# Attention beside a LoRA feed-forward block on one core: the inner loop's slots taken two at a time

## The chip, the cores and the metric

The kernel runs on one core of a Trainium2 chip. The metric is the device time of one execution in microseconds (us). The kernel before takes 565.59 us (median of three runs, 563.45 to 569.52). One further execution, taken by the hardware profiler, took 563.88 us; its instructions span 562.1 us.

## What is computed

Four sequences of 512 tokens, 128 channels. A layer norm, then two branches that are added to the input:

```python
x = L0_attn_inputs                         # (4, 512, 128)
xn = _layernorm(x, axis=-1)
x = x + attn(xn) + ffn(xn)

# attn: 16 query heads in 4 groups, one key/value head per group, 64 wide
q = rope(rms_norm(xn @ Wq.T)); k = rope(rms_norm(xn @ Wk.T)); v = xn @ Wv.T
scores = einsum('bhqd,bhkd->bhqk', q, k)
out = einsum('bhqk,bhkd->bhqd', softmax(scores), v) @ Wo.T

# ffn: three blocks, each y = linear(gelu(layernorm(linear(h)))), h = y + h
# linear = dequantised weights + low-rank term + bias
```

## The kernel before

The kernel is written engine by engine, with an order laid down by hand and semaphores between the engines. Work comes in 16 **groups** (4 sequences times 4 head groups), `n = 4*b + g`. A group is 16 **slots**: four heads times four key tiles of 128. Group 0 has a loop of its own, which the change leaves alone. Groups 1 to 15 run through `body(b, g)` of each engine.

In the rest of the document W is a wide TensorE matmul (512 or 384 columns, in the split fp32r form), p one of the narrow probability-times-value matmuls (65 columns, fp32), t one 128-column transpose, r the transpose of the row of maxima.

What TensorE does in slot `s` of group `n` (lines of the kernel before):

- `score_tile` (L768, L769): two W into `score_ps[s % 2]`. It waits until ScalarE's exponential of slot `s - 2` has freed the bank (`exp_done`).
- `max_tile` (L723): one W into `max_ps[s % 2]`, a score tile of the next group, from which VectorE takes the row maxima (`reduce_max`, L1021). It waits for the maximum of the tile two before (`max_done`). Without it the softmax would have no shift; the shift enters the score matmul L769 as a 65th row.
- `pv_tile` (L782): four fp32 matmuls, which the trace shows as eight, for the head whose exponentials were done in the four slots before.
- `scratch_work`: whatever `SCRATCH[s]` names. It uses one of two banks `scratch_ps`, in turn; a use waits until the use two before it has been read (`scratch_free`).

`SCRATCH` gives a full group this work: slot 0 r ("maxrow" 1), 1 "ffn1" (eight narrow fp32 matmuls, L899), 2 and 3 "turn" (four t each, L696), 4 to 7 "proj" (three W of 384 columns each, L702 to L704), 8 "ffn_turn" (four t), 9 r ("maxrow" 0), 10 and 11 "out_turn" (four t each), 12 "turn" (four t), 13 "out" (six W, L803 to L805), 14 "ffn2" (two 512-column fp32 passes, L910), 15 nothing or four t ("xn_turn" or "final"). Late groups lack some: "proj" stops after group 12, "turn" after group 13, and the feed-forward work is absent in groups 7, 11 and 15. Groups 1, 2, 4, 8, 12 and 15 have four t in slot 15. Group 1 has its r in slot 5 and none in slot 0.

The other engines follow slot by slot. ScalarE: `exp(n, s)` (L558), then the copies of that slot's scratch work; for a "turn" these are two copies of 64x512 (`round_hi`, L538). VectorE: at every fourth slot `normalise` (L1028, L1030), then `reduce_max`, then the slot's scratch work; for a "turn" one subtraction (`k_lo`, L1009) or two (`q_split`, L1014), the last of which frees the bank. GpSimd rotates and scales queries and keys for three groups ahead (`rotate`).

The maxima run one group ahead, `(n + 1) * 16 + s`. Group 1 starts three tiles behind and catches up: in the slots of `MAX_TWICE_1` it does two maximum tiles.

Of the kernel before, what the change touches and what calls it, by code (L numbers as in the profile page):

```python
# [40 lines left out]
SLOTS = 16  # L41
# [6 lines left out]

ROW_1_SLOT = 5
MAX_DONE_0 = 13  # L50
MAX_TWICE_1 = (5, 6, 7)
MAX_HI = 3


# [39 lines left out]
def max_tiles(b, g, s):  # L94

    n = b * GROUPS + g
    if n == 1:
        twice = sum(t < s for t in MAX_TWICE_1)
        first = n * SLOTS + MAX_DONE_0 + s + twice
        tiles = [first, first + 1] if s in MAX_TWICE_1 else [first]  # L100
    else:
        tiles = [(n + 1) * SLOTS + s]
    return [(i // SLOTS, i % SLOTS) for i in tiles if i < B * GROUPS * SLOTS]
# [16 lines left out]
def attention_ffn(nc, x, w_proj, wo, norm_w, qweights, scales, bias_rows, columns, lora_a, lora_b_t, tables,  # L120
                  identity, out):
    with ExitStack() as ctx:
# [171 lines left out]
        def uses_at(b, g, s):  # L294

            return plan.get((b, g, s), [])
# [224 lines left out]
        def _(act):  # L521
# [30 lines left out]
            def exp(n, s):  # L552

                j = n * SLOTS + s
                if s % NT == 0:
                    wait(act, pv_full, n * HG + s // NT - 1)
                act.wait_ge(score_full, j + 1)
                nc.scalar.activation(probs[s // NT % 2][:, s % NT, :], score_ps[s % 2][:],  # L558
                                     ACT.Exp).then_inc(exp_done, 1)
# [33 lines left out]
            def body(b, g):  # L593
                n = b * GROUPS + g
                for s in range(SLOTS):
                    exp(n, s)
                    if b == 0 and g < B - 1 and s == 13:
                        normalise_x(g + 1)
                    if g == 0 and s == 0:
                        copy_h0(b)  # L600
                    if g == 1 and s == 0 and b < B - 1:
                        if b == 0:
                            read(act, early["xn_turn", 1])
                        nc.scalar.activation(xn_hi[:], xn_t[:, (b + 1) * L:(b + 2) * L], ACT.Copy).then_inc(xn_hi_ready, 1)
                    if b == 0 and g == 1 and s == 4:
                        act.wait_ge(w_o_in, 16)
                        nc.scalar.activation(w_o_hi[:], w_o, ACT.Copy).then_inc(w_o_hi_ready, 1)
                    for what, arg, u in uses_at(b, g, s):
                        if what == "proj":
                            copy_raw(u, (g + 3) % GROUPS, arg)  # L610
                        elif what == "turn":
                            round_hi(u, (g + 2) % GROUPS, arg)
                        elif what == "maxrow":
                            copy_max(u, n if arg else n + 1, arg)
                        elif what == "out_turn":
                            round_o(u, arg)
                        elif what == "ffn_turn":
                            f = block_of(b, g)
                            nc.scalar.activation(act_t, full(act, u)[:], ACT.Gelu, bias=bet[:, f:f + 1],
                                                 scale=gam[:, f:f + 1]).then_inc(scratch_free[u.bank], 1)  # L620
                        elif what == "xn_turn":
                            copy(u, xn_t[:, arg * L:(arg + 1) * L], ALL)
                        elif what == "out" and g == 1:
                            copy(u, y_t[:], ALL)
# [3 lines left out]
            u = early["xn_turn", 0]  # L628
# [7 lines left out]
            for t in range(NT):  # L636
                u = early["proj", 0, t]
# [48 lines left out]
        def _(pe):  # L686
# [228 lines left out]

            def body(b, g):
                n = b * GROUPS + g
                for s in range(SLOTS):
                    score_tile(n, g, s)
                    tiles = max_tiles(b, g, s)  # L920
                    for m, tile in tiles[0:1]:
                        max_tile(m, tile)
                    hd = s // NT - 1
                    if hd >= 0:
                        pv_tile(n * HG + hd, g, hd, s % NT)
                    else:
                        pv_tile(n * HG - 1, (g + 3) % GROUPS, HG - 1, s % NT)
                    for m, tile in tiles[1:]:
                        max_tile(m, tile)
                    for what, arg, u in uses_at(b, g, s):  # L930
                        scratch_work(b, g, what, arg, u)

            batches(body)

# [44 lines left out]
        def _(dve):  # L979
# [38 lines left out]
            def reduce_max(m, s):  # L1018
                slot = m % GROUPS
                dve.wait_ge(max_full, m * SLOTS + s + 1)  # L1020
                nc.vector.tensor_reduce(neg_max[slot][:, s:s + 1], max_ps[s % 2][:], AX.X, ALU.max,  # L1021
                                        negate=True).then_inc(max_done, 1)
# [177 lines left out]
            def body(b, g):  # L1200
                n = b * GROUPS + g
                f = block_of(b, g)
                for s in range(SLOTS):
                    if s % NT == 0:
                        hd = s // NT - 2
                        normalise(n * HG + hd, hd % HG, g % 2 if hd >= 0 else (g + 1) % 2)
                    for m, tile in max_tiles(b, g, s):
                        reduce_max(m, tile)
                    if g == 1 and s == 0 and b < B - 1:
                        split_xn(b + 1, xn_t[:, (b + 1) * L:(b + 2) * L])  # L1210
                    if b == 0 and g == 1 and s == 7:
# [93 lines left out]
```

## Time and profile before

| | |
|---|---|
| median of three runs | 565.59 us |
| the profiled execution, span within it | 563.88 us, 562.1 us |
| TensorE matmul busy | 545.5 us, 97% |
| TensorE weight loads busy | 490.1 us, 87% |
| VectorE busy | 382.5 us, 68% |
| ScalarE busy | 323.5 us, 58% |
| GpSimd busy | 284.2 us, 51% |
| granted TensorE clock, mean | 0.996 |

"Busy" is the time in which an engine has an instruction under way. Matmuls are pipelined, so the bar of one runs over the start of the next: what a matmul costs is the distance from its start to the next one's start, and not its own length. The profile's group lines give busy time, mean length, and the idle time ahead of the group.

### The profile page before, as it was taken

What the parts mean: (1) busy time and instruction counts of PE and PEld (TensorE: products, weight loads), DVE (VectorE), ACT (ScalarE), POOL (GpSimd) and SP (SyncE); (2) the same over time, 40 slices, a digit from 0 to 9 for tenths busy, and PEclk for the clock granted to TensorE, in tenths of its full rate; (3) what the DMA queues carried; (4) which work ended last, traced back from release to release, by engine and by line L of the source; (5) the groups of instructions that cost most, each with busy time, mean ns of one, the idle gap of its engine ahead of it and who ended that gap; (6) DMA issues with size and microseconds to landing.
All of it is one profiled execution on the core that took longest, in us unless ns stands there. A gap on an engine that the chain in (4) does not pass through costs nothing.

```text
span 562.1 us, 9765 instructions
## 1 busy us (share of the span) xinstructions
PE 545.5 (97%) x3708; PEld 490.1 (87%) x3708; DVE 382.5 (68%) x780; ACT 323.5 (58%) x624; POOL 284.2 (51%) x172
## 2 busy tenths in 40 slices
PE   3799999999999999999999999999999999999998
PEld 2567889898999989899899989999899998889897
DVE  6985897677766776766666677666667766665423
ACT  4657557576575737557554755757465564636341
POOL 4799918648093562918457390845729093000000
PEclk9989999999999999999999999999999999999999
DMA  7021210100010000100001000100001010010000
GB/s 210 19 59 39 57 37 2 21 20 19 20 37 21 3 19 20 39 21 13 17 11 39 20 20 20 20 25 15 20 19 39 20 21 17 3 39 1 21 1 19
DMA packets 11166, 15.25 MB, mean 27 GB/s; under 512 B 1424, under 2 KB 8368, under 8 KB 11120
## 3 DMA queue, kind: packets, MB, share of 16 engines
q1 hardware_dynamic: 11120, 14.63, 11.3%
q8 instruction: 30, 0.49, 0.4%
q14 instruction: 16, 0.13, 0.1%
HBM read 5.05 MB, written 1.05 MB: 11 GB/s over the span
## 4 chain that ended last, share of the span: by engine, by line
PE 93%; DVE 3%; ACT 2%; issue 1%; DMA 0%; POOL 0%; DVEq 0%; POOLq 0%
PE pv_ps L782 37%; PE score_ps L768 11%; PE score_ps L769 10%; PE max_ps L723 10%; PE scratch_ps L696 8%; PE scratch_ps L702 2%; PE scratch_ps L899 2%; PE scratch_ps L910 2%; PE scratch_ps L704 2%; PE scratch_ps L703 2%; PE scratch_ps L803 1%; PE scratch_ps L804 1%; PE scratch_ps L805 1%; PE max_ps L731 1%; PE score_ps L811 1%
## 5 line engine op out<-in xcount | busy, mean ns | idle before, releaser
L782 PEld LDWEIGHTS pv_ps<-v_one,probs 128*128 128x128 f32 x2016 | 264.0, 191 | 22.2 <-issue 1.3
L782 PE MATMUL pv_ps<-v_one,probs 128*128 128x65 f32 x2016 | 252.5, 268 | 0.0
L1021 DVE TENSOR_REDUCE neg_max<-max_ps 128x1 f32<-128x512 f32 x256 | 173.1, 685 | 70.6 <-PE max_ps L723 64.8
L558 ACT ACTIVATE probs<-score_ps 128x512 f32<-128x512 f32 x256 | 152.3, 595 | 118.8 <-PE score_ps L769 114.9
L768 PE MATMUL score_ps<-q_split,k_hi 128*128 128x512 f32 x256 | 121.0, 472 | 0.0
L769 PE MATMUL score_ps<-q_hi,k_lo 65*128 65x512 f32 x256 | 101.3, 396 | 0.0
L723 PE MATMUL max_ps<-k_hi,q_split 128*128 128x512 f32 x237 | 94.4, 401 | 0.9 <-DVE neg_max L1021 0.8
L463 POOL TENSOR_TENSOR rotated<-raw 128x1280 f32<-128x1280 f32 x12 | 28.3, 2361 | 108.5 <-ACT v_one L524 108.5
L1014 DVE TENSOR_TENSOR q_split<-scratch_ps,q_hi 64x512 fp32r<-64x512 f32 x62 | 42.7, 689 | 19.8 <-ACT q_hi L538 19.3
L723 PEld LDWEIGHTS max_ps<-k_hi,q_split 128*128 128x128 f32 x237 | 44.7, 190 | 12.1 <-DVE neg_max L1021 2.3
L471 POOL TENSOR_TENSOR rms_rs<-sum_eps,minus_half 128x20 f32<-128x20 f32 x15 | 53.2, 3544 | 1.2
L768 PEld LDWEIGHTS score_ps<-q_split,k_hi 128*128 128x128 f32 x256 | 48.8, 191 | 4.9 <-issue 3.9
L527 ACT ACTIVATE raw<-scratch_ps 128x320 f32<-128x320 f32 x64 | 27.9, 436 | 42.7 <-PE scratch_ps L704 42.7
L769 PEld LDWEIGHTS score_ps<-q_hi,k_lo 65*128 65x128 f32 x256 | 49.0, 191 | 3.7 <-issue 2.9
L465 POOL TENSOR_TENSOR crossed<-raw,sin_w 128x640 f32<-128x640 f32 x30 | 46.2, 1562 | 1.5 <-DVE rotated L1102 1.5
L538 ACT ACTIVATE q_hi<-scratch_ps 64x512 fp32r<-64x512 f32 x60 | 35.6, 593 | 14.9 <-PE scratch_ps L696 12.5
L469 POOL TENSOR_TENSOR rotated<-raw,cos_w 128x1280 f32<-128x1280 f32 x15 | 43.8, 2920 | 0.0
L472 POOL TENSOR_TENSOR rotated<-rotated,crossed 128x1280 f32<-128x1280 f32 x15 | 43.7, 2913 | 0.0
L481 POOL TENSOR_TENSOR f_var<-f_mv,ln_eps 128x4 f32<-128x4 f32 x12 | 2.4, 203 | 78.2 <-DVE f_mv L1181 78.2
L475 POOL TENSOR_TENSOR rotated<-rotated,rms_rs 128x1280 f32<-128x1280 f32 x15 | 35.0, 2334 | 1.2
L1046 DVE TENSOR_TENSOR o_lo<-scratch_ps,o_hi 128x512 fp32r<-128x512 f32 x31 | 21.3, 688 | 17.8 <-ACT o_hi L542 17.8
L696 PE MATMUL scratch_ps<-ident,rotated 128*128 128x128 f32 x188 | 28.4, 274 | 2.5 <-DVE rotated L1102 1.3
(136 smaller groups left out, 667.6 us busy)
## 6 DMA issues: line engine op xcount, KB each, us to landing
q_split<-q_hi SPq DMA_DIRECT2D x32, 256.0 KB, 3.0
out_tok<-x SPq DMA_DIRECT2D x5, 256.0 KB, 3.3
out<-out_tok SPq DMA_DIRECT2D x3, 256.0 KB, 3.6
xn_t<-w_proj SPq DMA_DIRECT2D x1, 576.0 KB, 5.9
h<-x SPq DMA_DIRECT2D x2, 256.0 KB, 3.2
o_tok<-wo SPq DMA_DIRECT2D x1, 512.0 KB, 3.4
q_hi<-max_row SPq DMA_DIRECT2D x31, 4.0 KB
o_tok<-qweights SPq DMA_DIRECT2D x1, 384.0 KB, 5.3
```

What stands on the lines that cost most here:

```text
L465: nc.gpsimd.tensor_tensor(halves(crossed[:])[:, :, :, s, :], halves(r[:])[:, :, :, 1 - s, :], halves(sin_w[:])[:, :, :, s, :], ALU.mult).t ...
L469: nc.gpsimd.tensor_tensor(dst[:], r[:], cos_w[:], ALU.mult).then_inc(pool_step, 1)
L471: nc.gpsimd.tensor_tensor(rms_rs[:], sum_eps[:], minus_half[:], ALU.pow).then_inc(pool_step, 1)
L472: nc.gpsimd.tensor_tensor(dst[:], dst[:], crossed[:], ALU.add).then_inc(pool_step, 1)
L558: nc.scalar.activation(probs[s // NT % 2][:, s % NT, :], score_ps[s % 2][:], ACT.Exp).then_inc(exp_done, 1)
L696: last = nc.tensor.transpose(ps[:, c * P:(c + 1) * P], tiles(c), ident[:])
L723: nc.tensor.matmul(max_ps[s % 2][:], q_split[slot][:, s // NT, (s % NT) * P:(s % NT + 1) * P], k_hi[slot][:], start=True, stop=True).then_ ...
L768: nc.tensor.matmul(score_ps[s % 2][:], k_hi[g][:, keys], q_split[g][:, hd, :], start=True, stop=False)
L769: nc.tensor.matmul(score_ps[s % 2][:], k_lo[g][0:65, keys], q_hi[g][0:65, hd, :], start=False, stop=True).then_inc(score_full, 1)
L782: last = nc.tensor.matmul(pv_ps[hd % 2][:, c * 65:(c + 1) * 65], probs[hd % 2][:, kc, c * P:(c + 1) * P], v_one[slot][:, kc, :], start=(kc ...
L1014: last = nc.vector.tensor_tensor(q_split[slot][64:128, head, :], ps[64 * k:64 * k + 64, :], q_hi[slot][0:64, head, :].bitcast(F32), ALU.su ...
L1021: nc.vector.tensor_reduce(neg_max[slot][:, s:s + 1], max_ps[s % 2][:], AX.X, ALU.max, negate=True).then_inc(max_done, 1)
```

## The change

Three things change in `body`, in groups 1 to 15 alone. TensorE takes the slots in rounds of two: four score W, both maximum tiles, both slots' scratch work, then both `pv_tile` calls (a third maximum tile, in group 1, stands between these two). ScalarE does both exponentials of a round ahead of the copies of both slots. VectorE does both maxima ahead of the other work of both slots. Since only pairs count now, `MAX_TWICE_1` becomes (3, 5, 7), one double slot per round.

```diff
-MAX_TWICE_1 = (5, 6, 7)
+MAX_TWICE_1 = (3, 5, 7)
...
                 for s in range(SLOTS):
-                    exp(n, s)
+                    if s % 2 == 0:
+                        exp(n, s)
+                        exp(n, s + 1)
...
-                for s in range(SLOTS):
-                    score_tile(n, g, s)
-                    tiles = max_tiles(b, g, s)
-                    for m, tile in tiles[0:1]:
-                        max_tile(m, tile)
+
+                def pv(s):
                     hd = s // NT - 1
                     if hd >= 0:
                         pv_tile(n * HG + hd, g, hd, s % NT)
                     else:
                         pv_tile(n * HG - 1, (g + 3) % GROUPS, HG - 1, s % NT)
-                    for m, tile in tiles[1:]:
+
+                for first in range(0, SLOTS, 2):
+                    both = (first, first + 1)
+                    for s in both:
+                        score_tile(n, g, s)
+                    tiles = [tile for s in both for tile in max_tiles(b, g, s)]
+                    for m, tile in tiles[0:2]:
                         max_tile(m, tile)
-                    for what, arg, u in uses_at(b, g, s):
-                        scratch_work(b, g, what, arg, u)
+                    for s in both:
+                        for what, arg, u in uses_at(b, g, s):
+                            scratch_work(b, g, what, arg, u)
+                    pv(first)
+                    for m, tile in tiles[2:]:
+                        max_tile(m, tile)
+                    pv(first + 1)
...
-                    for m, tile in max_tiles(b, g, s):
-                        reduce_max(m, tile)
+                    if s % 2 == 0:
+                        for m, tile in max_tiles(b, g, s) + max_tiles(b, g, s + 1):
+                            reduce_max(m, tile)
```

TensorE in group 4 before, the end of slot 2 (its two score matmuls stand just above), slot 3 and the start of slot 4. A row is a line, an operation, its result and operands and the size; a pv matmul that the trace shows twice stands here once.

```order
L723 MATMUL max_ps0<-k_hi1,q_split1 128x512
L782 MATMUL pv_ps1<-v_one3,probs1 128x65 x4
L696 MATMUL scratch_ps1<-ident,rotated0 128x128 x4
L768 MATMUL score_ps1<-q_split0,k_hi0 128x512
L769 MATMUL score_ps1<-q_hi0,k_lo0 128x512
L723 MATMUL max_ps1<-k_hi1,q_split1 128x512
L782 MATMUL pv_ps1<-v_one3,probs1 128x65 x4
L696 MATMUL scratch_ps0<-ident,rotated0 128x128 x4
L768 MATMUL score_ps0<-q_split0,k_hi0 128x512
L769 MATMUL score_ps0<-q_hi0,k_lo0 128x512
L723 MATMUL max_ps0<-k_hi1,q_split1 128x512
```

The same place after the change, from the second maximum tile of round (2, 3) to the first proj matmul of round (4, 5):

```order
L725 MATMUL max_ps1<-k_hi1,q_split1 128x512
L698 MATMUL scratch_ps1<-ident,rotated0 128x128 x4
L698 MATMUL scratch_ps0<-ident,rotated0 128x128 x4
L784 MATMUL pv_ps1<-v_one3,probs1 128x65 x8
L770 MATMUL score_ps0<-q_split0,k_hi0 128x512
L771 MATMUL score_ps0<-q_hi0,k_lo0 128x512
L770 MATMUL score_ps1<-q_split0,k_hi0 128x512
L771 MATMUL score_ps1<-q_hi0,k_lo0 128x512
L725 MATMUL max_ps0<-k_hi1,q_split1 128x512
L725 MATMUL max_ps1<-k_hi1,q_split1 128x512
L704 MATMUL scratch_ps1<-w_hi,xn_hi 128x384
```

The transposes stood last in their slots, between pv and the next score matmul; now both sets stand between the maximum tiles and pv, and a pv matmul is what comes ahead of the next score matmul.

ScalarE at the same place of group 4 before, slots 2 to 4 (`k_hi2` and `q_hi2` are the copies of the two "turn" slots):

```order
L558 ACTIVATE probs0<-score_ps0 128x512 [waits score_full]
L538 ACTIVATE k_hi2<-scratch_ps1 64x512 [waits scratch_full1]
L538 ACTIVATE k_hi2<-scratch_ps1 64x512
L558 ACTIVATE probs0<-score_ps1 128x512 [waits score_full]
L538 ACTIVATE q_hi2<-scratch_ps0 64x512 [waits scratch_full0]
L538 ACTIVATE q_hi2<-scratch_ps0 64x512
```

And after the change:

```order
L558 ACTIVATE probs0<-score_ps0 128x512 [waits score_full]
L558 ACTIVATE probs0<-score_ps1 128x512 [waits score_full]
L538 ACTIVATE k_hi2<-scratch_ps1 64x512 [waits scratch_full1]
L538 ACTIVATE k_hi2<-scratch_ps1 64x512
L538 ACTIVATE q_hi2<-scratch_ps0 64x512 [waits scratch_full0]
L538 ACTIVATE q_hi2<-scratch_ps0 64x512
```

The second exponential has moved ahead of the first slot's copies, and the four copies now stand in one row. VectorE's `q_split2` work (L1014 before, L1024 after), which waits for the last of these copies, keeps its place behind `k_lo2`; only the maximum between the two has moved ahead of both.

## Rows read from the trace of the kernel before

**Rows 1.** Page, parts 1, 2: busy time and share by engine; granted clock by slice

```profile
PE 545.5 (97%) x3708; PEld 490.1 (87%) x3708; DVE 382.5 (68%) x780; ACT 323.5 (58%) x624; POOL 284.2 (51%) x172
...
PEclk9989999999999999999999999999999999999999
```

**Rows 2.** Waits of TensorE by the maxima: total us, times, longest

```profile
PE max_ps L723 <- DVE neg_max L1021: 0.8, 2, 0.4
```

**Rows 3.** Page, part 5, groups: busy us, mean ns of one, idle before

```profile
L782 PE MATMUL pv_ps<-v_one,probs 128*128 128x65 f32 x2016 | 252.5, 268 | 0.0
...
L696 PE MATMUL scratch_ps<-ident,rotated 128*128 128x128 f32 x188 | 28.4, 274 | 2.5 <-DVE rotated L1102 1.3
```

**Rows 4.** Timeline, TensorE, a plain slot: start, us, line, work, count

```profile
505.08 0.48 PE L768 MATMUL score_ps<-q_split,k_hi 128*128 128x512 f32 x1
505.39 0.39 PE L769 MATMUL score_ps<-q_hi,k_lo 65*128 65x512 f32 x1
505.63 0.39 PE L723 MATMUL max_ps<-k_hi,q_split 128*128 128x512 f32 x1
505.86 1.00 PE L782 MATMUL pv_ps<-v_one,probs 128*128 128x65 f32 x8
506.67 0.47 PE L768 MATMUL score_ps<-q_split,k_hi 128*128 128x512 f32 x1
```

**Rows 5.** Timeline, TensorE, epilogue: four transposes and sixteen pv matmuls

```profile
552.21 0.60 PE L696 MATMUL scratch_ps<-ident,o_tok 128*128 128x128 f32 x4
552.64 1.90 PE L944 MATMUL pv_ps<-v_one,probs 128*128 128x65 f32 x16
```

**Rows 6.** Timeline, TensorE, end of the second "turn" slot of group 6

```profile
245.22 0.61 PE L696 MATMUL scratch_ps<-ident,rotated 128*128 128x128 f32 x4
245.58 0.48 PE L768 MATMUL score_ps<-q_split,k_hi 128*128 128x512 f32 x1
245.90 0.40 PE L769 MATMUL score_ps<-q_hi,k_lo 65*128 65x512 f32 x1
```

**Rows 7.** Timeline, TensorE weight load behind the pv run of rows 4

```profile
506.64 0.19 PEld L768 LDWEIGHTS score_ps<-q_split,k_hi 128*128 128x128 f32 x1
```

**Rows 8.** Timeline, TensorE weight load behind the transposes of rows 6

```profile
245.56 0.19 PEld L768 LDWEIGHTS score_ps<-q_split,k_hi 128*128 128x128 f32 x1
```

**Rows 9.** Timeline, TensorE, group 6, end of a slot with r

```profile
257.63 0.27 PE L748 MATMUL scratch_ps<-ident,neg_max 128*8 128x128 f32 x1
257.66 0.48 PE L768 MATMUL score_ps<-q_split,k_hi 128*128 128x512 f32 x1
257.98 0.40 PE L769 MATMUL score_ps<-q_hi,k_lo 65*128 65x512 f32 x1
```

**Rows 10.** Timeline, ScalarE, group 6, copies of both "turn" slots

```profile
243.89 1.21 ACT L538 ACTIVATE k_hi<-scratch_ps 64x512 fp32r<-64x512 f32 x2 [0.92 <-PE scratch_ps L696]
245.12 0.60 ACT L558 ACTIVATE probs<-score_ps 128x512 f32<-128x512 f32 x1
245.86 1.21 ACT L538 ACTIVATE q_hi<-scratch_ps 64x512 fp32r<-64x512 f32 x2
```

**Rows 11.** Timeline, VectorE, group 6, the subtractions of the second "turn"

```profile
247.18 1.39 DVE L1014 TENSOR_TENSOR q_split<-scratch_ps,q_hi 64x512 fp32r<-64x512 f32 x2 [0.56 <-ACT q_hi L538]
```

**Rows 12.** Timeline, TensorE, group 6, end of a "proj" slot

```profile
249.73 0.34 PE L704 MATMUL scratch_ps<-w_hi,xn_lo 128*128 128x384 f32 x1
249.90 0.39 PE L768 MATMUL score_ps<-q_split,k_hi 128*128 128x512 f32 x1
```

**Rows 13.** Timeline, TensorE, group 13, the second wait of rows 2

```profile
477.57 0.40 PE L769 MATMUL score_ps<-q_hi,k_lo 65*128 65x512 f32 x1
478.37 0.50 PE L723 MATMUL max_ps<-k_hi,q_split 128*128 128x512 f32 x1 [0.41 <-DVE neg_max L1021]
478.71 0.55 PE L782 MATMUL pv_ps<-v_one,probs 128*128 128x65 f32 x4
```

**Rows 14.** Timeline, GpSimd: the end of a rotation, ahead of group 6

```profile
237.34 2.33 POOL L475 TENSOR_TENSOR rotated<-rotated,rms_rs 128x1280 f32<-128x1280 f32 x1
```

## The prediction

> **What bounds the kernel now.** I read the busy shares first. TensorE has a matmul under way in 97% of the span, the others in 51% to 68%, and its clock is granted at 90% or more (the upper level, 2.4 GHz) from the fourth of 40 slices on [rows 1]. Bars of matmuls overlap, so 97% alone proves little. The waits say more: in groups 1 to 15 the matmuls themselves wait twice for a maximum, 0.8 us together [rows 2], and for no exponential. So the loop runs at the sum of TensorE's own steps, and a new order is worth what it does to these steps and to waits.
>
> A step is the distance between two starts. The plain slot [rows 4], three W and eight p, takes 506.67 - 505.08 = 1.59 us. Its W follow each other at 0.23 us (505.39, 505.63, 505.86), except that the step from the first is 0.31, since that one's start is recorded before its weights are in. A p's own bar is some 0.27 us long [rows 3]. The last of eight p therefore starts at 505.86 + 1.00 - 0.275 = 506.585: seven steps in 0.725 us. The sixteen p of the epilogue [rows 5] take fifteen steps in 1.90 - 0.275 = 1.625 us. The eight extra steps are 0.90, so a p costs 0.1125 us, and the first step of a run is only 0.725 - 6 x 0.1125 = 0.05 us, since that p found its weights loaded under the wide matmul before it.
>
> Now add up: 3 x 0.233 + 8 x 0.1125 = 1.60 us, which is the slot. **No switching cost is left over.** The 0.08 us that the first W behind a run of p pays (0.31 against 0.23) is given back by the short first step of the next run. Halving the number of switches loses both.
>
> **The change, part by part.**
>
> *Plain and "proj" slots.* The same W and p in longer runs: 12 W steps and 16 p steps stay what they were. In "proj" slots three W of 0.17 us each are added [rows 12], before and after. I take 0.
>
> *Slots that end in a transpose.* Here the order does matter. Behind p, the load for the next W starts 0.055 us after the last p has started (506.64 against 506.585) [rows 7], and the second score matmul starts 0.40 us after that p (0.085 + 0.31) [rows 4]. Behind t, whose bar is 0.274 [rows 3], the last t starts at 245.22 + 0.61 - 0.274 = 245.556, the load at 245.56 at once [rows 8], and the second score matmul at 245.90, 0.34 us later [rows 6]. An r gives the same: 257.63 to 257.98 is 0.35 [rows 9]. So each slot that ends in t or r is 0.05 us shorter than its matmuls' sum, because the long transpose covers a load that p leaves bare. After the change p ends every round, and this is lost. Lost exits, from the slot table: seven in a full group (slots 0, 2, 3, 8, 9, 10, 11; the one of 12 stays, as "out" follows it within the round), one more where slot 15 has transposes. Group 1 has slot 5 instead of slot 0. By groups 1 to 15: 8+8+7+8+7+7+6+8+7+7+6+8+7+5+3 = 102, and 102 x 0.05 = **+5.1 us**.
>
> *"ffn1" and "ffn2".* These 24 fp32 blocks ended their slots too. Nothing I show isolates them; the bound is 0 below and the same 0.05 each above, +1.2. I take a quarter, **+0.3**, as ffn1 is made of paired passes like p.
>
> *The scratch banks.* Two uses now follow at once, each bank is wanted back one round later, and both uses are served one after the other. The tight pair is "turn" (2, 3) ahead of "proj" (4, 5). Before, the second "turn" ends with a t at 245.556; its copies start 0.30 later (245.86) [rows 10]; its two subtractions end at 247.18 + 1.39 = 248.57 [rows 11], 3.01 us after that t. After, ScalarE has the k_hi pair just before it. That pair starts 0.31 after its own last t, which is 0.44 (four steps of 0.11) ahead of the second's, and takes 1.23. So q_hi begins 1.23 + 0.31 - 0.44 = 1.10 us after the last t, 0.80 later than before, and the bank is free 3.01 + 0.80 = 3.81 us after it. When is it wanted? A round (2, 3) is twice a turn slot (1.98, which is 1.60 + 4 x 0.11 less 0.05) plus the lost 0.1, so 4.06 us. Its last t starts 0.31 + 5 x 0.233 + 7 x 0.11 = 2.24 us after its start. The second proj's weights load 0.31 + 5 x 0.233 + 2 x 0.17 = 1.82 us into the next round. That is 4.06 - 2.24 + 1.82 = 3.64 us after the t: late by 0.17, some 0.2 with the wake-up. This happens in groups 1 to 12, **+2.4 us**. Bounds: 0, if one of the starts is 0.2 off, and 0.5 each (+6) if VectorE comes late as well. Queued behind this wait is all of TensorE's stream, nothing shorter.
>
> *Waits that vanish.* In group 13 a maximum tile waits for VectorE: it starts 0.80 after L769 where 0.23 is usual, and the next step is 0.34, not 0.23 [rows 13], 0.68 us in all. The other wait of [rows 2], near 81 us, is in group 1's three double slots in a row; spread out, it should go too. Together **-1.3**. In group 1, however, VectorE waits for a third maximum before it splits a "turn"; I add **+0.2**.
>
> *What stays covered.* The exponential of a slot, 0.6 us, has a whole round before its bank is wanted. GpSimd's rotation ends at 237.34 + 2.33 = 239.67 [rows 14], 3.5 us ahead of the first t of the "turn" slots, and its input comes sooner than before; if that cover went, the turn and everything behind it would wait. The DMA that places a row of maxima has half a group.
>
> Sum: 5.1 + 0.3 + 2.4 + 0.2 - 1.3 = **+6.7 us**. On the profiled execution, 563.88 us, this gives 570.6; that execution is 1.7 us under the median of 565.59, on which the sum gives 572.3. I forecast 571.5.
>
> **A rule weighed.** The weight load behind p starts 0.055 us after p does [rows 7], though its data were ready long before; so only one load is ever ahead here. The Trainium skill, "TensorE: Matmul & The Clock Gate", section on the array's architectural detail, says that TensorE's queue can pull weight loads ahead of matmuls in flight. If it did so past a run of p, no exit would be bare and the 102 exits would cost nothing: that is rival B below. The same page's section on LDWEIGHTS puts a load at its columns over 1.2, 107 ns for 128 columns; an estimate by that page makes p a load-bound step, and the trace's 0.1125 us agrees.
>
> **The rivals.**
>
> *A, waits don't come.* The bank is free in time: 5.1 + 0.3 - 1.3 = +4.1, 568.0 to 569.7. For it: the margin missed is 0.17 us out of 3.6. Against: each part of the chain is a row. Chance 0.17.
>
> *B, the loads are hidden.* Exits cost nothing, the bank wait stays: +1.3, 565.2 to 566.9. Against: rows 7 and 8 show the difference. Chance 0.10.
>
> *C, faster.* The 0.08 us at every run's end is a real cost of going from p to W and the short first step a matter of how starts are recorded. There are 120 switches fewer: 120 x 0.08 = 9.6 us saved, less 1.3 net of the waits, so 555.6 to 557.3. It decides if more than half of the 0.08 is real. Against: 1.60 us from parts equals the slot, so nothing is left for it. Chance 0.07.
>
> *D, VectorE's bunched work holds up more.* Round (10, 11) has two maxima, a sum of squares and two subtractions, and "out" in slot 13 waits for both; the ffn rounds hold a table load on ScalarE twice. I find about 0.3 us to spare there. If that is gone, another 0.5 us in each of the 12 groups, and the turn wait grows to 0.4: 6 + 2.4 = 8.4 on top of 6.7, +15, so 579 to 581. Chance 0.11.
>
> The forecast has 0.55.
>
> **How the numbers follow.** The forecast's own bounds are +4.5 (no more than half the bank wait) to +10, 568 to 576. To hold 8 in 10 the range takes in A and the upper part of B and the near edge of D: 565.5 to 577.5. One per cent, 5.7 us, is about what a measurement of this kernel can tell from no change. C alone is faster by more: 0.07. Within 1% are A, B and a fifth of the forecast: 0.17 + 0.10 + 0.11 = 0.38. The rest is slower: 0.55.
>
> **What would show it.** In the changed profile a round without scratch work should take 3.18 us, twice the plain slot, and round (2, 3) 4.06 us rather than 2 x 1.98. The step from the last p to the second score matmul should be 0.40 in every round. The first matmul of the second "proj" in round (4, 5) should show a wait for q_split, near 0.2 us, in twelve groups; its absence means A. The waits of the maximum tiles should be gone. If a plain round is clearly under 3.18, C holds and the forecast's sign is wrong; if TensorE idles ahead of "out", D.

## The result, and the profile after

The changed kernel takes 578.75 us, the median of four executions (574.57 to 583.63). The kernel before takes 565.62 us (563.45 to 569.52). The ratio is 1.021, with a 95% interval of 1.0158 to 1.0262: slower, though the interval leaves open whether by a full 2%. Two of the four executions ran some 8 us longer (582.27 and 583.63) at a mean granted clock of 0.98, while the other two (575.23, the profiled one, and 574.57) ran at 1.00; so the traces are compared by their own times, 563.88 us before and 575.23 us after, a difference of 11.35 us. The forecast was +6.7.

From the page of the changed kernel, its span, busy shares and the group of the p:

```profile
span 573.4 us, 9765 instructions
...
PE 554.3 (97%) x3708; PEld 489.7 (85%) x3708; DVE 380.2 (66%) x780; ACT 315.4 (55%) x624; POOL 284.2 (50%) x172
...
L784 PE MATMUL pv_ps<-v_one,probs 128*128 128x65 f32 x2016 | 240.3, 272 | 0.0
```

TensorE still has 97% of a longer span. A p's bar is 272 ns, 268 before [rows 3]. Nothing here says where 11 us went; steps and waits do. From here on I compare the stretch from the first score matmul of group 1 to the end, which leaves group 0 out. Its two rows, before and after (from and to, length; busy time and count of TensorE, weight loads, VectorE, ScalarE, GpSimd; granted clock; DMA share, GB/s):

```profile
68.92:562.10 493.18, 489.59 (x3424) 447.94 (x3423) 330.10 (x676) 283.04 (x535) 227.22 (x130) 1.00 0.09 20
```

```profile
68.89:573.43 504.54, 499.20 (x3424) 448.58 (x3423) 327.05 (x676) 275.35 (x535) 228.26 (x130) 1.00 0.09 20
```

The clock is 1.00 in both. The stretch grew by 11.36 us, so the whole difference lies in it.

**The waits** of TensorE in that stretch, after the change (total us, times, longest):

```profile
PE scratch_ps L901 <- ACT h L582: 2.1, 3, 0.7
PE scratch_ps L750 <- ACT v_one L524: 0.3, 1, 0.3
PE scratch_ps L704 <- DVE q_split L1024: 0.2, 1, 0.2
```

No maximum tile waits any more [rows 2]. A wait for `h` stands there that the forecast did not have. The forecast's wait for `q_split` is named once only, in group 1; in groups 2 to 12 it is shorter and shows as a step that is too long. It has to be read from the timeline.

**The rounds.** The length of a round is the distance between the starts of its first score matmul and the next round's. Timeline of TensorE after, group 6, round (2, 3) and the head of round (4, 5):

```profile
246.13 0.48 PE L770 MATMUL score_ps<-q_split,k_hi 128*128 128x512 f32 x1
...
247.62 1.04 PE L698 MATMUL scratch_ps<-ident,rotated 128*128 128x128 f32 x8
248.49 1.90 PE L784 MATMUL pv_ps<-v_one,probs 128*128 128x65 f32 x16
250.20 0.47 PE L770 MATMUL score_ps<-q_split,k_hi 128*128 128x512 f32 x1
250.51 0.39 PE L771 MATMUL score_ps<-q_hi,k_lo 65*128 65x512 f32 x1
...
252.03 0.33 PE L706 MATMUL scratch_ps<-w_hi,xn_lo 128*128 128x384 f32 x1
252.34 0.41 PE L704 MATMUL scratch_ps<-w_hi,xn_hi 128*128 128x384 f32 x1
252.59 0.33 PE L705 MATMUL scratch_ps<-w_lo,xn_hi 128*128 128x384 f32 x1
```

Round (2, 3) takes 250.20 - 246.13 = 4.07 us, 4.06 in most groups; rounds with no scratch work take 3.18 or 3.19. The last p starts at 248.49 + 1.90 - 0.275 = 250.115 and the second score matmul 0.395 later. All three are the forecast's numbers. Then the second proj starts 0.31 behind L706, where 0.17 is usual, and the step that follows is 0.25 instead of 0.17: 0.22 us lost. Its cause, on ScalarE and VectorE, and the weight load of the second proj:

```profile
248.26 1.21 ACT L538 ACTIVATE k_hi<-scratch_ps 64x512 fp32r<-64x512 f32 x2 [0.30 <-PE scratch_ps L698]
249.49 1.21 ACT L538 ACTIVATE q_hi<-scratch_ps 64x512 fp32r<-64x512 f32 x2
```

```profile
250.80 1.39 DVE L1024 TENSOR_TENSOR q_split<-scratch_ps,q_hi 64x512 fp32r<-64x512 f32 x2 [0.54 <-ACT q_hi L538]
```

```profile
252.31 0.19 PEld L704 LDWEIGHTS scratch_ps<-w_hi,xn_hi 128*128 128x128 f32 x1 [0.26 <-issue]
```

The last t starts at 247.62 + 1.04 - 0.275 = 248.385, and the bank is free at 250.80 + 1.39 = 252.19, 3.81 us later, as worked out ahead. The weights of the second proj load only after that, at 252.31.

**The new wait.** TensorE and ScalarE after, in round (0, 1) of group 4, where a new sequence begins and ScalarE copies `h`, the input of "ffn1":

```profile
174.39 0.27 PE L750 MATMUL scratch_ps<-ident,neg_max 128*8 128x128 f32 x1
175.37 1.16 PE L901 MATMUL scratch_ps<-w_ffn,h 128*128 128x128 f32 x8 [0.70 <-ACT h L582]
```

```profile
173.71 1.08 ACT L558 ACTIVATE probs<-score_ps 128x512 f32<-128x512 f32 x2 [3.03 <-PE score_ps L771]
174.68 0.63 ACT L582 ACTIVATE h<-xn_t 128x512 f32<-128x512 f32 x1
```

And before, at the same place, ScalarE and TensorE's "ffn1":

```profile
171.64 0.60 ACT L558 ACTIVATE probs<-score_ps 128x512 f32<-128x512 f32 x1 [1.06 <-PE score_ps L769]
172.13 0.62 ACT L582 ACTIVATE h<-xn_t 128x512 f32<-128x512 f32 x1
```

```profile
174.09 1.11 PE L899 MATMUL scratch_ps<-w_ffn,h 128*128 128x128 f32 x8
```

Before, the copy ran beside slot 0's pv and was over at 172.75, while "ffn1" first ran at 174.09. Now it stands behind both exponentials, and "ffn1" comes right after r, ahead of pv: it wants `h` at 174.5 and gets it at 175.31. These rounds take 5.17 us in groups 4, 8 and 12, against 4.18 elsewhere: three times 0.99 us.

### The profile page after: what moved, and what is told of

The parts are those of the page before. It is cut to its first block, busy times and chain, and to the rows that moved or that the text cites. A ratio compares the mean times of both kernels' runs of the same rounds, so it can differ in the third digit from the quotient of the medians.

```text
span 573.4 us, 9765 instructions
## 1 busy us (share of the span) xinstructions
PE 554.3 (97%) x3708; PEld 489.7 (85%) x3708; DVE 380.2 (66%) x780; ACT 315.4 (55%) x624; POOL 284.2 (50%) x172
## 4 chain that ended last, share of the span: by engine, by line
PE 92%; ACT 3%; DVE 2%; DMA 2%; issue 1%; SPq 0%; ACTq 0%; DVEq 0%
PE pv_ps L784 38%; PE score_ps L770 12%; PE score_ps L771 10%; PE max_ps L725 9%; PE scratch_ps L698 7%; PE scratch_ps L901 2%; PE scratch_ps L704 2%; PE scratch_ps L912 2%; PE scratch_ps L705 2%; PE scratch_ps L706 2%; DMA xn_t<-w_proj 1%; PE scratch_ps L805 1%; PE scratch_ps L807 1%; PE scratch_ps L806 1%; PE max_ps L733 1%; ACT probs L558 1%
## 5 line engine op out<-in xcount | busy, mean ns | idle before, releaser
L558 ACT ACTIVATE probs<-score_ps 128x512 f32<-128x512 f32 x256 | 139.9, 595 | 210.3 <-PE score_ps L771 209.9
L784 PEld LDWEIGHTS pv_ps<-v_one,probs 128*128 128x128 f32 x2016 | 240.3, 192 | 8.6 <-issue 4.7
L784 PE MATMUL pv_ps<-v_one,probs 128*128 128x65 f32 x2016 | 240.3, 272 | 0.0
L1031 DVE TENSOR_REDUCE neg_max<-max_ps 128x1 f32<-128x512 f32 x256 | 164.8, 685 | 97.8 <-PE max_ps L725 94.9
L770 PE MATMUL score_ps<-q_split,k_hi 128*128 128x512 f32 x256 | 112.6, 440 | 0.5 <-DMA q_hi<-max_first 0.5
L725 PE MATMUL max_ps<-k_hi,q_split 128*128 128x512 f32 x237 | 75.6, 398 | 0.0
L1024 DVE TENSOR_TENSOR q_split<-scratch_ps,q_hi 64x512 fp32r<-64x512 f32 x62 | 42.8, 690 | 15.1 <-ACT q_hi L538 14.5
L1038 DVE RECIPROCAL inv_sum<-pv_ps 128x4 f32<-128x4 f32 x63 | 11.3, 180 | 41.9 <-PE pv_ps L784 41.3
L698 PEld LDWEIGHTS scratch_ps<-ident,rotated 128*128 128x128 f32 x188 | 22.3, 141 | 7.4 <-issue 1.9
```

The lines of the kernel that those rows point to most:

```text
L698: last = nc.tensor.transpose(ps[:, c * P:(c + 1) * P], tiles(c), ident[:])
L725: nc.tensor.matmul(max_ps[s % 2][:], q_split[slot][:, s // NT, (s % NT) * P:(s % NT + 1) * P], k_hi[slot][:], start=True, stop=True).then_ ...
L770: nc.tensor.matmul(score_ps[s % 2][:], k_hi[g][:, keys], q_split[g][:, hd, :], start=True, stop=False)
L784: last = nc.tensor.matmul(pv_ps[hd % 2][:, c * 65:(c + 1) * 65], probs[hd % 2][:, kc, c * P:(c + 1) * P], v_one[slot][:, kc, :], start=(kc ...
L1024: last = nc.vector.tensor_tensor(q_split[slot][64:128, head, :], ps[64 * k:64 * k + 64, :], q_hi[slot][0:64, head, :].bitcast(F32), ALU.su ...
```

## The experiments

The theory: three losses that add up, the lost exits, the bank wait in round (4, 5), and the late copy of `h`. An exit is what follows the last p of a run, and a lost exit is one where a p and no longer a t or r stands ahead of the next W, so that the load of that W is no longer covered. Rivals: B (loads of the next score matmul hidden), C (switches between long and short matmuls cost time), D (VectorE's bunched work), and that pairing on TensorE alone, or on the other engines alone, does it all. "Changed kernel" and "kernel before" name what each edit is made to; the last column is the stretch defined above.

The ratio is to executions of the kernel before that were taken together with the experiment.

| experiment | made to | us | ratio to before, 95% | stretch, us |
|---|---|---|---|---|
| kernel before | | 565.62 | | 493.18 |
| changed kernel | | 578.75 | 1.021 (1.0158 to 1.0262) | 504.54 |
| copy of h first | changed | 572.45 | 1.0132 (1.0102 to 1.0161) | 501.64 |
| that, and one round mended | changed | 569.12, one execution | | 498.42 |
| slots, scratch work first | before | 571.71 | 1.0128 (1.0059 to 1.0198) | 498.08 |
| pv between the scratch works | changed | 571.24 | 1.0118 (1.0059 to 1.0177) | 497.12 |
| scratch work last | changed | 577.41 | 1.0223 (1.0199 to 1.0247) | 505.06 |
| rounds on TensorE alone | changed | 603.95, one execution | | 534.18 |
| rounds on the others alone | before | 574.34, one execution | | 501.94 |
| transposes woven into pv, slots | before | 553.64 | 0.9797 (0.9736 to 0.9857) | 483.08 |
| the same, spread double slots | before | 555.17, one execution | | 482.95 |
| woven, in rounds | changed | 560.21 | 0.9926 (0.989 to 0.9962) | 489.27 |

### The copy of h

```diff
                     if s % 2 == 0:
+                        if g == 0 and s == 0:
+                            copy_h0(b)
                         exp(n, s)
                         exp(n, s + 1)
...
-                    if g == 0 and s == 0:
-                        copy_h0(b)
```

> Changed kernel, but in groups 4, 8 and 12 ScalarE copies h ahead of the two exponentials instead of behind them. Theory: the three rounds (0, 1) that take 5.17 us instead of 4.18 wait for this copy alone. Then they fall to 4.18 and the span from 573.4 to about 570.4 us; all other rounds stay. Rival (those rounds wait for something else, such as the bank of the row of maxima): 5.17 stays, or falls by less than half.

The three rounds fell to 4.19 or 4.20 us, every other round stayed, and the stretch is 504.54 - 501.64 = 2.90 us shorter, against some 3 expected. One line of ScalarE's order was worth a quarter of the whole loss.

### That, and round (4, 5) mended

With the copy first, the first pv is put between the two "proj" uses of round (4, 5), and of no other round:

```diff
-                    for s in both:
+                    for s in both[:1] if first == 4 else both:
                         for what, arg, u in uses_at(b, g, s):
                             scratch_work(b, g, what, arg, u)
                     pv(first)
+                    if first == 4:
+                        for what, arg, u in uses_at(b, g, 5):
+                            scratch_work(b, g, what, arg, u)
```

> Changed kernel with h copied ahead of the exponentials, and in round (4, 5) alone the first pv put between the two uses of the scratch banks. Theory: the second proj of that round waits for the bank of the second turn, and 0.9 us of pv cover it: round (4, 5) 4.21 to 4.24 instead of 4.45 in groups 2 to 12, all else as with h first. From the start of group 1 to the end 501.8 - 2.6 = 499 us or a little more. Rival (a matmul step of its own in runs of six proj matmuls): 4.45 stays and (6, 7), which is still a run of six, would show it too.

Timeline of TensorE in group 6, round (4, 5), and the stretch:

```profile
250.32 0.42 PE L704 MATMUL scratch_ps<-w_hi,xn_hi 128*128 128x384 f32 x1
...
250.75 0.34 PE L706 MATMUL scratch_ps<-w_hi,xn_lo 128*128 128x384 f32 x1
250.93 1.00 PE L784 MATMUL pv_ps<-v_one,probs 128*128 128x65 f32 x8
```

```profile
68.92:567.34 498.42, 495.69 (x3424) 449.20 (x3423) 326.73 (x676) 275.73 (x535) 227.71 (x130) 1.00 0.09 20
```

The second proj now finds its bank free. Round (4, 5) takes 4.24 us instead of 4.45, and in group 1 4.70 instead of 5.63. The stretch is another 501.64 - 498.42 = 3.22 us shorter: 11 x 0.21 = 2.3 in groups 2 to 12, and 0.9 in group 1. That leaves 498.42 - 493.18 = 5.24 us for the exits and what goes with them, with no wait of TensorE in the stretch.

### The exits without any pairing

In the kernel before, slot by slot, the scratch work is moved ahead of pv:

```diff
                     for m, tile in tiles[0:1]:
                         max_tile(m, tile)
+                    for what, arg, u in uses_at(b, g, s):
+                        scratch_work(b, g, what, arg, u)
...
-                    for what, arg, u in uses_at(b, g, s):
-                        scratch_work(b, g, what, arg, u)
```

> Kernel before, slot by slot, with one edit: the scratch work stands ahead of pv in each slot instead of behind it. No round, no pairing. Theory: the 102 cheap exits are lost here as well and 13 more (slot 12), but no other cost of the pairing comes: a turn slot takes 2.03 instead of 1.98, the span is 562.1 + 5.1 to 6 = 567.2 to 568.5 us. Rival (the 0.05 us belongs to the pairing): the span stays within 1 us of 562.1.

Timeline of TensorE, group 5, a "turn" slot, and the stretch:

```profile
216.88 0.47 PE L768 MATMUL score_ps<-q_split,k_hi 128*128 128x512 f32 x1
...
217.65 0.60 PE L696 MATMUL scratch_ps<-ident,rotated 128*128 128x128 f32 x4
218.09 1.00 PE L782 MATMUL pv_ps<-v_one,probs 128*128 128x65 f32 x8
218.90 0.48 PE L768 MATMUL score_ps<-q_split,k_hi 128*128 128x512 f32 x1
```

```profile
75.97:574.05 498.08, 495.35 (x3424) 446.75 (x3423) 333.23 (x675) 287.78 (x535) 224.92 (x128) 1.00 0.09 20
```

The same matmuls take 2.02 to 2.04 us; with t last the slot took 1.98. A full group (group 5) goes from 33.15 to 33.59 us, 0.44 for its eight exits. The stretch is 4.9 us longer; a little under the 5.1 to 6 expected, since the two waits of [rows 2] went here too. No matmul waits in it, and no engine works in pairs. So the loss is one of order on TensorE alone: B would have made these slots 1.98. The mended rounds above lose the same: 0.46 in group 5, and 5.24 in the stretch. That makes eight exits there too, where the prediction counted seven.

### Where pv stands between the scratch works

First, in each round: scratch work of the first slot, its pv, scratch work of the second, its pv. Then both scratch works behind both pv.

```diff
-                    for s in both:
-                        for what, arg, u in uses_at(b, g, s):
-                            scratch_work(b, g, what, arg, u)
+                    for what, arg, u in uses_at(b, g, first):
+                        scratch_work(b, g, what, arg, u)
                     pv(first)
...
+                    for what, arg, u in uses_at(b, g, first + 1):
+                        scratch_work(b, g, what, arg, u)
                     pv(first + 1)
```

> Changed kernel, but each round runs: scores, maxima, scratch work of the first slot, pv, scratch work of the second slot, pv. Every round still ends in pv. Theory: the waits come from scratch uses standing back to back, and go when 0.9 us of pv stand between them: round (4, 5) from 4.45 to 4.21, the three rounds (0, 1) from 5.17 to 4.2 to 4.3, so 2.9 + 2.8 us less: about 567.8. The lost exits stay: round (2, 3) remains 4.06. Rival (the cost is in the pairing as such, with matmul steps of its own): (4, 5) stays at 4.45 and the span above 571.

Round (4, 5) takes 4.24 us and the stretch 497.12, as the bank wait's theory has it; round (0, 1) of groups 4, 8 and 12 takes 4.28, as expected. What I had not expected is round (2, 3): 4.02, not 4.06. The four t that now stand between the two pv runs cover the first load of the second run of p, a second cheap entry. (The first step of a run of p that follows a longer matmul is 0.05 us and not 0.11; that is what I call a cheap entry.)

```diff
-                    for s in both:
-                        for what, arg, u in uses_at(b, g, s):
-                            scratch_work(b, g, what, arg, u)
...
                     pv(first + 1)
+                    for s in both:
+                        for what, arg, u in uses_at(b, g, s):
+                            scratch_work(b, g, what, arg, u)
```

> Changed kernel, but the scratch work of both slots stands behind both pv calls and so ends the round. Theory: a round that ends in a transpose or r gets its 0.05 us back, one of the two lost per round: round (2, 3) 4.01 instead of 4.06, four such rounds in a full group, some 55 in all, 2.8 us less. The h wait goes (pv covers it), 3 less. The wait for the bank between (2, 3) and (4, 5) stays, as the distance is the same. About 567.6. Rival (the load behind a run is hidden anyway): (2, 3) stays 4.06.

Here the exits came back as expected: round (2, 3) 4.01, (8, 9) 3.60, (14, 15) 3.64. But the kernel takes 577.41 us where 567.6 was expected, and the stretch is 505.06 us, 0.5 longer than the changed kernel's. Its longest wait, in group 1, and what the clock did around it (rows of the stretches as above, the granted clock third from the end):

```profile
85.04 0.50 PE L725 MATMUL max_ps<-k_hi,q_split 128*128 128x512 f32 x1 [2.62 <-DVE neg_max L1031]
```

```profile
82.50:85.00 2.50, 0.00 (x0) 0.00 (x0) 2.42 (x6) 1.76 (x3) 0.00 (x0) 1.00 0.51 105
85.00:90.00 5.00, 4.96 (x21) 4.34 (x22) 3.44 (x14) 1.82 (x6) 1.28 (x3) 0.66 0.00 0
```

The "turn" of round (2, 3) is now ready only as the next round begins, and VectorE splits it ahead of freeing the maximum tile. Group 1 takes 39.95 us instead of 35.96; without it the stretch would be 3.5 us shorter than the changed kernel's. In the other groups round (4, 5) grew too, from 4.45 to 4.53, and (6, 7) from 4.24 to 4.35. That is rival D's mechanism, in an order of TensorE that the change does not have.

### Which engine's pairing does what

TensorE in rounds, ScalarE and VectorE slot by slot:

```diff
-                    if s % 2 == 0:
-                        exp(n, s)
-                        exp(n, s + 1)
+                    exp(n, s)
...
-                    if s % 2 == 0:
-                        for m, tile in max_tiles(b, g, s) + max_tiles(b, g, s + 1):
-                            reduce_max(m, tile)
+                    for m, tile in max_tiles(b, g, s):
+                        reduce_max(m, tile)
```

> Changed kernel with TensorE in rounds but ScalarE and VectorE slot by slot as before (exponential, copies, exponential; maximum, other work, maximum). Theory: TensorE's own steps make the lost exits, so these stay: round (2, 3) 4.06, (8, 9) 3.74. The h wait of rounds (0, 1) shrinks, as h is then copied behind one exponential, not two: 4.7 instead of 5.17. VectorE now splits the first turn ahead of the second maximum, so the wait in (4, 5) stays about 4.45. From the start of group 1 to the end: 503 us against 504.7 (changed) and 493.2 (before). Rival (the order on ScalarE and VectorE costs): 495 or less.

Expected 503, measured 534.18. Two waits of TensorE (total, times, longest), and the costlier one on ScalarE's timeline in group 5:

```profile
PE score_ps L768 <- ACT probs L558: 12.2, 12, 1.0
...
PE scratch_ps L702 <- DVE q_split L1022: 5.4, 12, 0.5
```

```profile
236.65 1.28 ACT L619 ACT_TABLE_LOAD   x1
237.95 0.78 ACT L619 ACTIVATE y_tok<-scratch_ps,cols 128x512 f32<-128x512 f32 x1
238.74 1.28 ACT L558 ACT_TABLE_LOAD   x1
240.04 0.60 ACT L558 ACTIVATE probs<-score_ps 128x512 f32<-128x512 f32 x1
```

The exponential of slot 9 stands behind gelu and both table loads, and TensorE, a round ahead, wants that slot's bank: L768 waits until 240.69. Round (10, 11) takes 6.96 us instead of 4.06, more than the wait, since the matmuls behind it ran slow too; the granted clock of the next 2.5 us was 0.50:

```profile
241.00:243.50 2.50, 2.50 (x10) 2.09 (x9) 1.39 (x2) 0.36 (x2) 0.00 (x0) 0.50 0.01 2
```

The round takes this long in groups 2 to 6 and 9, and 5.3 us in groups 1, 8, 10, 12, 13 and 14. Round (4, 5) takes 4.93 where 4.45 was expected, with the wait for q_split shown above. The exits and the copy of h were as expected (round (2, 3) 4.08, round (0, 1) 4.67). So the pairing on the other two engines is what makes rounds on TensorE bearable, and it is not free, as the reverse shows: TensorE by slot, ScalarE and VectorE in pairs.

```diff
-                    exp(n, s)
+                    if s % 2 == 0:
+                        exp(n, s)
+                        exp(n, s + 1)
...
-                    for m, tile in max_tiles(b, g, s):
-                        reduce_max(m, tile)
+                    if s % 2 == 0:
+                        for m, tile in max_tiles(b, g, s) + max_tiles(b, g, s + 1):
+                            reduce_max(m, tile)
```

> Kernel before with TensorE slot by slot, and only ScalarE and VectorE in rounds. Theory: TensorE's steps stay those of before (slot 3: 1.98), but every copy of a first slot now waits for the second slot's score matmuls, and every subtraction for the second maximum, so banks come free a slot later; waits at the scratch banks appear. From the start of group 1 to the end: 493.2 to 500 us. Rival (the order there carries the change's cost): 504 us.

The stretch is 501.94, 8.8 us longer than before, with TensorE's order untouched, and more than the 493.2 to 500 expected. Slot 10 takes 2.32 us instead of 1.99, slot 12 2.21, slot 1 2.83 in groups 4, 8 and 12 instead of 2.48 (the copy of h again). TensorE and ScalarE of group 5:

```profile
230.09 1.00 PE L784 MATMUL pv_ps<-v_one,probs 128*128 128x65 f32 x8
231.23 0.63 PE L698 MATMUL scratch_ps<-ident,o_tok 128*128 128x128 f32 x4
```

```profile
230.31 0.78 ACT L621 ACTIVATE y_tok<-scratch_ps,cols 128x512 f32<-128x512 f32 x1
```

Gelu ends at 230.31 + 0.78 = 231.09; only then is its bank free for the transposes, which otherwise follow the last p 0.11 us on. In slots a pair on ScalarE delays everything of the first slot by one exponential. In rounds TensorE is later too, and most of that is covered.

### What a better order gives

If a t covers the load of the p behind it, then t and p should be mixed. In the kernel before, slot by slot, one transpose is put behind each of the four pv matmuls (each two p) instead of four behind all of them:

```diff
+                    if between:
+                        between(kc)
```

```diff
+                        def between(c):
...
+                            t = nc.tensor.transpose(got[0][:, c * P:(c + 1) * P], got[1](c), ident[:])
```

> Kernel before, slot by slot, with the four transposes of a turn woven into the slot's pv: two pv matmuls as the trace counts them, one transpose, four times over. Theory: a p behind a t finds its weights loaded, which saves 0.056 us, and a run of t has only one such place where woven ones have four. 87 sets of four t, three more places each: 261 x 0.056 = 14.6 us less than before, span about 547.5; slot 3 takes 1.81 instead of 1.98. Rival (the 0.05 us belongs to the change from W to p and W alone): span 562, slot 3 1.98. Rival (each change between kinds costs): span above 565.

```profile
238.01 0.33 PE L782 MATMUL pv_ps<-v_one,probs 128*128 128x65 f32 x2
238.17 0.28 PE L955 MATMUL scratch_ps<-ident,rotated 128*128 128x128 f32 x1
238.29 0.33 PE L782 MATMUL pv_ps<-v_one,probs 128*128 128x65 f32 x2
238.46 0.28 PE L955 MATMUL scratch_ps<-ident,rotated 128*128 128x128 f32 x1
```

Two p and a t take 0.285 us (238.17 to 238.46) where three separate steps would be 0.34. A "turn" slot takes 1.84 us instead of 1.98, and the kernel 553.64 us, some 2% faster than before, and faster than both kernels by more than the interval. The stretch fell by 10.1 us, not by 14.6: a slot gives 0.14, not 0.17, and slot 10 stays at 1.97, because the score matmul of slot 11 then waits for the exponential of slot 9, which stands behind two table loads, as above (in group 6 that exponential ends at 254.73 and the matmul starts at 254.79). In groups 7 and 11, which have no gelu, slot 10 takes 1.84 like the others.

A variant of it spreads group 1's double slots as the change does:

```diff
-MAX_TWICE_1 = (5, 6, 7)
+MAX_TWICE_1 = (3, 5, 7)
```

> Woven slots with the double maximum tiles of group 1 in slots 3, 5, 7 instead of 5, 6, 7. Theory: the wait of a maximum tile for VectorE in group 1 goes, 0.7 to 0.9 us less in that group (34.4 before), the rest as in the woven slots. Rival (it moves to slot 7, where VectorE has a long subtraction): group 1 stays within 0.3 us of 34.4.

Group 1 takes 34.39 us, with 34.40 in the other, so the expected 0.7 to 0.9 us did not come: the wait for a maximum in this group only moved, from 0.43 us behind the first of the old double slots to 0.27 us in slot 4, behind the new one. In slots the spreading gains nothing.

Last, the changed kernel with the copy first, each pv behind or woven with its own slot's scratch work:

```diff
+                    for i, s in enumerate(both):
+                        between, uses = weave(uses_at(b, g, s))
...
+                        pv(s, between)
...
-                    pv(first)
...
-                    pv(first + 1)
```

> Changed kernel with three edits: h copied ahead of the exponentials, the scratch work of the first slot ahead of or within the first pv and that of the second likewise, and each set of four transposes woven into its pv as in the run by slots. Theory: pairing as such is neutral, what counts is how many p follow a long matmul and how many W follow a p. Round (2, 3) then takes 3.62 to 3.66 us, twice the woven slot, and the span is 548 to 550 us, within 2 us of the woven slots. Rival (rounds cost by themselves): more than 5 us above the woven slots.

Expected 548 to 550, measured 560.21. Round (2, 3) is 3.69 to 3.70, twice the woven slot. But the turn ends later in it, and the bank wait is back, in 11 groups (round (4, 5) 4.63, its wait up to 0.2 us); in group 1 a maximum tile waits as well, and rounds (2, 3) and (4, 5) take 4.68 and 6.09:

```profile
PE scratch_ps L704 <- DVE q_split L1065: 2.3, 11, 0.2
PE max_ps L725 <- DVE neg_max L1072: 1.8, 2, 1.3
```

With the same matmuls woven in the same way, the stretch is 489.27 - 483.08 = 6.2 us longer in rounds than in slots. Round (4, 5) makes 3.5 of it (11 x 0.32) and group 1 another 1.3. Rounds give TensorE nothing, and their waits cost.

## Why the prediction was right or wrong

The sign was right, slower, and most of the chain of steps that it rests on; the size was short. By the profiled executions +11.35 stands against +6.7, and against +10 as the upper bound of the forecast's own sum. The median of the four executions, 578.75, is past the range's end of 577.5; the profiled one, 575.23, lies inside the range. Step by step:

- **No switching cost** (plain round 3.18 us): measured 3.18 to 3.19. Rival C, with 0.08 us less per switch, is refuted.
- **102 lost exits, +5.1.** The mechanism was right, the count and the size were short. The second score matmul comes 0.395 us after the last p, with 0.40 forecast, and scratch-first slots show the loss by itself. But the exit of slot 12, which the prediction kept since "out" follows it within the round, is lost as well: slots 12 to 15 of group 13, which has that "turn", grow from 9.02 to 9.08 us in the mended kernel, and those of group 14, which hasn't, only from 8.62 to 8.64. What counts is the runs of p: one that starts behind a long matmul and ends at a t is cheap to enter and bares no load, one that ends at a W bares one. Before, slot 12 was a run of the first kind and slot 13 one of the second; joined they are one of the second kind, and the gain of slot 12 is gone. By group the mended kernel lost 0.28 us for five exits (group 14), 0.46 for eight (group 5) and 0.18 for three (group 15), so about 0.057 each, an estimate. With the 13 of slot 12 (groups 1 to 13) there are 115 of them, and 115 x 0.057 = 6.6. The Trainium skill, "TensorE: Matmul & The Clock Gate", architectural detail, has TensorE's queue pull weight loads ahead of matmuls in flight. One load ahead is all that these runs show: in the trace of every run here each of the 3708 loads starts after the matmul just ahead of its own has started. Rival B is refuted.
- **"ffn1" and "ffn2", +0.3.** Measured next to nothing. Round (0, 1) of the changed kernel is 0.05 us longer than its two slots in groups with ffn1 and 0.06 in groups 7 and 11, which have none. Round (14, 15) is 0.10 longer in group 5, which has ffn2 (4.05 against 3.95), and 0.09 in group 7, which has not; so it comes from the order of p and W around "out", and round (12, 13) gives 0.04 of it back. Round (14, 15) of group 7, before and after (rows of the stretches as above):

```profile
298.54:301.64 3.10, 3.10 (x24) 2.84 (x22) 2.44 (x4) 1.19 (x2) 3.10 (x2) 1.00 0.55 136
```

```profile
304.19:307.38 3.19, 3.19 (x24) 2.92 (x24) 1.82 (x3) 1.09 (x2) 3.19 (x2) 1.00 0.50 125
```

- **Vanished waits, -1.3.** In group 13 of the changed kernel round (6, 7) takes 3.19 us, where slots 6 and 7 took 3.88 with the wait: 0.7 vanished, as forecast. Group 1 gives the same: 35.02 in the mended kernel against 35.22, although it lost nine exits, 0.5. Exits 6.6 and waits -1.4 make 5.2, for the 5.24 measured. The forecast had 5.1 + 0.3 - 1.3 = 4.1 for the three together.
- **The bank wait, +2.4, and group 1, +0.2.** The mended round returned 3.2 us. In groups 2 to 12 it is 0.21 each, 2.3 in all, the forecast's size. In group 1 it is 0.9 instead of 0.4: after the second proj, r waits as well, for the copy of `v_one`. Rival A is refuted.
- **What stays covered.** This is the step that failed. It listed the exponential, GpSimd's rotation and the DMA, and left out ScalarE's copy of h, which has a place of its own between the exponentials and the scratch copies, and a reader on TensorE that the change moved ahead of pv. The forecast had nothing for it; it cost 2.9 us.

The three add up: 5.24 + 3.22 + 2.90 = 11.36 us. Rival D named a wait for bunched work on another engine, which is the kind of thing that happened, but at the wrong engine and place: rounds (10, 11) took 4.06 us with no wait.

What is not settled: the split of the 5.24 us between exits and vanished waits is worked out from round lengths, and no run takes slot 12's exit alone. The rest of the medians' difference (13.1 against 11.35) lies in the two longer executions, of which there is no trace.

## What to carry to other kernels

Count the weight loads left bare. A short matmul behind a short one shows its load, and behind a long one it does not; joining two runs of short matmuls that both end at a wide one changes nothing, but a long-streaming transpose between short ones, or at the end of a run, is worth 0.05 us each time, and weaving them gave 2%. Count these places before and after, and not only what ends a slot: a run that is joined to the next loses its own. When two items are paired on an engine, list everything that stands behind the second of them, each with its reader and the moment it is wanted, one-off copies too. And look at each bank's two uses back to back: a reuse that had a slot of slack now has what the slower copying engine leaves.

## What the runs showed of the hardware

The granted clock of TensorE can fall in group 0, which no edit touches. Three stretches of the scratch-first slots' execution:

```profile
50.00:60.00 10.00, 10.00 (x53) 7.66 (x51) 7.00 (x11) 6.09 (x11) 9.92 (x7) 0.80 0.26 54
60.00:70.00 10.00, 10.00 (x38) 9.03 (x39) 5.41 (x10) 2.38 (x4) 9.84 (x4) 0.50 0.18 52
70.00:80.00 10.00, 10.00 (x63) 8.94 (x62) 7.35 (x13) 5.83 (x11) 1.36 (x1) 0.84 0.26 53
```

The clock is at its lower level, 1.2 GHz, for all of 60 to 70 us, and 38 matmuls start in 10 us where the kernel before starts 67. Ahead of it, from 44 us on, TensorE had waited only once, for 0.5 us. Group 1 starts at 75.97 us instead of 68.92, and the span, 574.1 us, is 6.9 longer than the 567.2 of two other executions of the same kernel. The traced execution of "pv between" has the same (0.50 from 60 to 70 us) and starts group 1 at 73.69. Of the two longer executions of the changed kernel there is no trace. Why one execution has it and the next not, no run here settles. After the 2.62 us wait above, by contrast, the clock of the next 5 us was 0.66, and after the 1.02 us wait of the rounds on TensorE alone it was 0.50 from 241.0 to 243.5 us: there the engine had stood idle before it fell.

A table load on ScalarE took 1.28 us, and each gelu is paid with two, one ahead of it and one ahead of the next exponential.
